# Layer 2's pre-softmax weights formed by one spreading product a head and a VectorE sum, and layer 0's adjacency turned in bf16

## The diff under test

Layer 2's targets' and sources' numbers now come out of the `h2` products as 40 extra columns. VectorE puts them into `ends`, TensorE turns `ends` (step `rows`), ScalarE copies the result to `lr`, and one K=32 product a head with `one_row` (a single one in each column) spreads the targets' row over 128 partitions (step `strips`). VectorE then adds that, the source's number and the mask in one operation for each tile of a head (step `sum`). The steps `pairs`, `scores` and `more` of C go. Stage A's integer adjacency is turned into bf16 instead of f32, and its transposes run in bf16. TURNS is another order.

```diff
-FOUR = (("scores", 0), ("more", 0), ("slope", 0), ("top", 0), ("slope", 1), ("exp", 0), ("top", 1), ("exp", 1),
-        ("scores", 1), ("more", 1), ("slope", 2), ("turn", 0), ("move", 0), ("top", 2), ("slope", 3), ("exp", 2), ("turn", 1), ("move", 1),
+FOUR = (("rows",), ("strips",), ("sum", 0), ("sum", 1), ("edges",), ("slope", 0), ("slope", 1), ("top", 0), ("exp", 0), ("top", 1), ("exp", 1),
+        ("slope", 2), ("slope", 3), ("turn", 0), ("move", 0), ("top", 2), ("exp", 2), ("turn", 1), ("move", 1),
...
-FIRST_STEP = {"A": 0, "B": 23, "C": 28, "D": 16}
+FIRST_STEP = {"A": 0, "B": 22, "C": 27, "D": 16}
-TURNS = ("DACDDADBCADACDBCADAABDDCBDADDBABDDCDADBDDACDCAAACADABDDBACADBDDDADACBCDABCDDCAADACBDCACDAABBDDAAAAAC"
-         "ADCDDCDAADBCADBCCBBACBDACDBCABCACCBDAAADCCAACBBDACCDCAAABACBCCAAACDDDBDACDCCCDDAA")
+TURNS = ("CADADCBDDDADBABABABADDDADDBBDDCDADCBDACCDDDAACACBADCAABDCABDADADACADCCBDADBCACDDABCCDADDDBBADDAAAACA"
+         "CCAADADCCAADCDACDCAAABDCBABDBCDABAAAADCABACCCAABCDDBBCACADDCDABDDACCCCCCDBDBADCA")
...
-        adjf = of("AB", "adjf", [P, NT, N])
+        adjf = {"A": sb("adjf_A", [P, NT, N], BF16), "B": sb("adjf_B", [P, NT, N])}
+        adjT_psum = bank["A"][0][:, 0, :].bitcast(BF16).rearrange("p (t c) -> p t c", t=NT)
...
-                        act.wait_ge(sem("C", "s_psum"), nth("C", "s_psum", at, h + 1))
-                        act.wait_ge(sem("C", "more"), nth("C", "more", at, h + 1))
-                        nc.scalar.activation(ww[:, h], b[h % 2][:], ACT.Relu, scale=SLOPE - 1.0).then_inc(sem("C", "z_slope"), 1)
+                        act.wait_ge(sem("C", "s_sum"), nth("C", "s_sum", at, NT * (h + 1)))
+                        act.wait_ge(sem("C", "edges"), nth("C", "edges", at, 1))
+                        nc.scalar.activation(pr["C"][:, h], ww[:, h], ACT.Relu, scale=SLOPE - 1.0).then_inc(sem("C", "z_slope"), 1)
...
-                                m = nc.tensor.transpose(b[0][:, k, t * P:(t + 1) * P], adjf["A"][:, t, k * P:(k + 1) * P], ident[:])
+                                m = nc.tensor.transpose(adjT_psum[:, k, t * P:(t + 1) * P], adjf["A"][:, t, k * P:(k + 1) * P], identb[:])
...
-                            if s == "C":
-                                for r in range(2):
-                                    for t in range(NT):
-                                        mm(bank["C"][r][:, t, :], identb[:], mask["C"][:, t, :], t == 0, False)
...
-                                    if s == "C":
-                                        m = mm(to, lr[at_rows, 0, t * P:(t + 1) * P], lr[at_rows, 1, :], False, t == NT - 1)
...
-                        for k in range(KT):
-                            m = mm(b[0][:, 0, :], wlr_s[:, k].rearrange("p h d -> p (h d)"), hT["C"][:, k, :], k == 0, k == KT - 1)
-                        m.then_inc(sem("C", "lr_psum"), 1)
...
-                            m = mm(flat(b[t])[:, 0:D + ES], hT["C"][:, k, t * P:(t + 1) * P], wl2_s[:, k, :], k == 0, k == KT - 1)
+                            m = mm(flat(b[t])[:, 0:D + EC], hT["C"][:, k, t * P:(t + 1) * P], wl2_s[:, k, :], k == 0, k == KT - 1)
                         m.then_inc(sem("C", "l2_psum"), 1)
+                    if what == "rows":
+                        pe.wait_ge(sem("C", "h2_ready"), nth("C", "h2_ready", at, 2))
+                        pe.wait_ge(sem("C", "ends_ready"), nth("C", "ends_ready", at, 2))
+                        for t in range(NT):
+                            m = nc.tensor.transpose(b[1][:, 0, t * P:(t + 1) * P], ends[:, t, :], ident[:])
+                        m.then_inc(sem("C", "lr_psum"), 1)
+                    if what == "strips":
+                        pe.wait_ge(sem("C", "lr_ready"), nth("C", "lr_ready", at, 1))
+                        for h in range(H2):
+                            strip = slice(HD * (h % 2), HD * (h % 2 + 1))
+                            mm(b[h % 2][:, h // 2, :], one_row[strip, h // 2, :], lr[strip, :], True, True).then_inc(sem("C", "s_psum"), 1)
...
+                        V.tensor_copy(ends[:, t, :].rearrange("p (r c) -> p r c", c=HD)[:, 0:2, 0:4 * TYPES],
+                                      b[t][:, 1, 0:EC].rearrange("p (r c) -> p r c", r=2)).then_inc(sem("C", "ends_ready"), 1)
+                    if what == "sum":
+                        dve.wait_ge(sem("C", "s_psum"), nth("C", "s_psum", at, H2))
...
+                        for h in (2 * arg[0], 2 * arg[0] + 1):
+                            for t in range(NT):
+                                V.scalar_tensor_tensor(ww[:, h, t, :], b[h % 2][:, h // 2, :], src_of(h, t, 0), mask["C"][:, t, :], ALU.add, ALU.add)\
+                                    .then_inc(sem("C", "s_sum"), 1)
...
-                            V.tensor_tensor_reduce(pr["C"][:, h, t, :], b[h % 2][:, t, :], ww[:, h, t, :],
+                            V.tensor_tensor_reduce(pr["C"][:, h, t, :], ww[:, h, t, :], pr["C"][:, h, t, :],
                                                    -1.0, HUGE, ALU.add, ALU.min, nmax["C"][:, h, t:t + 1]).then_inc(sem("C", "negmax"), 1)
...
-                        V.tensor_scalar(lr[:, 1, :], b[0][:, 0, :], unit[:, 2:3], unit[:, 1:2], ALU.mult, ALU.add).then_inc(sem("C", "lr_ready"), 1)
```

More of the change, by code:

```diff
@@ L33 @@
 EVEN = 0.25 * N * N
-OTHERS = 3 + H2 * (7 * TYPES + 2 * (TYPES - 1))
+OTHERS = H2 * (7 * TYPES + 2 * (TYPES - 1)) + H2 * NT
 ROWS = ["bv", "bo0", "ln1_g", "ln1_b", "b2", "ln2_g", "ln2_b", "l1_bias", "l2_g", "l2_b", "bo3"]
@@ L69 @@
           ("msg",), ("upd",), ("mean", 0), ("mean", 1), ("mean_add", 0), ("mean_add", 1)),
-    "C": (("prepare",), ("stats", "pre"), ("scale", "pre"), ("norm", "pre"), ("relu", "pre"), ("pairs",), ("h2", 0), ("h2", 1), ("edges",),
+    "C": (("prepare",), ("stats", "pre"), ("scale", "pre"), ("norm", "pre"), ("relu", "pre"), ("h2", 0), ("h2", 1),
           *FOUR, ("types_out",), ("types_add",), ("types_mean",), ("types_gain",), ("types_end", 0), ("types_end", 1)),
@@ L90 @@
           "l1_psum": 2, "hm_ready": 1, "upd_ready": 1, "msg_psum": 2, "deg_step": 6, "msg_ready": 2, "xb_ready": 2},
-    "C": {"adj_loaded": 16, "beyond_col": 1, "beyond_flag": 1, "mask_ready": 1, **LN, "lr_psum": 1, "lr_ready": 2, "l2_psum": 2, "h2_ready": 2,
-          "others": OTHERS, "edges": 1, "more": H2, "x_bias": 1, "s_psum": 4, "z_slope": 4, "negmax": 8, "probs": 8, "pT_psum": 4, "pT_ready": 4,
+    "C": {"adj_loaded": 16, "beyond_col": 1, "beyond_flag": 1, "mask_ready": 1, **LN, "count_psum": 1, "l2_psum": 2, "h2_ready": 2, "ends_ready": 2, "lr_psum": 1, "lr_ready": 1,
+          "others": OTHERS, "edges": 1, "x_bias": 1, "s_psum": 4, "s_sum": 8, "z_slope": 4, "negmax": 8, "probs": 8, "pT_psum": 4, "pT_ready": 4,
           "rinv": 1, "pv_done": 2, "ctxT_ready": 1, "c2_ready": 8, "c2_psum": 1, "o2_ready": 1,
@@ L118, in build @@
         wl1_s = sb("wl1_s", [P, KT, 2 * D])
-        wl2_s = sb("wl2_s", [P, KT, D + ES])
+        wl2_s = sb("wl2_s", [P, KT, D + EC])
         ablk_s = sb("ablk_s", [P, KT, EC])
-        wlr_s = sb("wlr_s", [P, KT, H2, HD])
-        unit = sb("unit", [P, 3])
+        unit, one_row = sb("unit", [P, 2]), sb("one_row", [P, 2, P])
         rows_s = sb("rows_s", [P, len(ROWS), D])
@@ L151, in build @@
         spare, beyond_col, beyond_flag = sb("spare", [P, NT, N], BF16), sb("beyond_col", [P, 1]), sb("beyond_flag", [P, 1], I32)
-        lr = sb("lr", [P, 2, N])
-        esd, other = sb("esd", [P, NT, ES]), sb("other", [P, NT, N], BF16)
+        lr = sb("lr", [P, N])
+        ends, other = sb("ends", [P, NT, P]), sb("other", [P, NT, N], BF16)
         xbias = of("CD", "xbias", [P, NT, D])
@@ L181, in row, with src_of @@
             return rows_s[:, ROWS.index(name), :]
+        def src_of(h, t, e):
+            c = HD * (h % 2) + 2 * TYPES * (h // 2) + TYPES + e
+            return ends[:, t, c:c + 1]
         def rowt(name):
@@ L405, in go @@
                         if later(at):
-                            act.wait_ge(sem("C", "lr_psum"), past("C", "lr_psum", at))
+                            act.wait_ge(sem("C", "count_psum"), past("C", "count_psum", at))
                         nc.scalar.activation(spare[:], adji["C"][:], ACT.Square, bias=power[:, 0:1], accum_out=beyond_col[:])\
@@ L457, in go @@
                         nc.scalar.activation(hm[:, :, 0:D], b[1][:], ACT.Copy).then_inc(sem("B", "hm_ready"), 1)
-                    if what == "pairs":
+                    if what == "rows":
                         act.wait_ge(sem("C", "lr_psum"), nth("C", "lr_psum", at, 1))
-                        nc.scalar.activation(lr[:, 0, :], b[0][:, 0, :], ACT.Identity, bias=unit[:, 0:1], scale=unit[:, 1:2]).then_inc(sem("C", "lr_ready"), 1)
+                        nc.scalar.activation(lr[:], b[1][:, 0, :], ACT.Copy).then_inc(sem("C", "lr_ready"), 1)
                     if what == "h2":
                         t = arg[0]
-                        act.wait_ge(sem("C", "l2_psum"), nth("C", "l2_psum", at, t + 1))
```

(93 more changed lines are left out.)

16 lines of the change are left out of this document (6 added, 10 removed).

## The program it belongs to

```python
allowed = (adj > 0) | (jnp.swapaxes(adj, 1, 2) > 0) | eye            # layer 0
...
h = jnp.einsum('bnd,hde->bhne', nodes_embed, W)                      # layer 2
e_src = jnp.einsum('bhne,hte->bhtn', h, a_src)
e_dst = jnp.einsum('bhne,hte->bhtn', h, a_dst)
for t in range(n_types):
    mask = (node_adj == t + 1).astype(h.dtype)[:, None]
    weight = weight + mask * (e_src[:, :, t, :, None] + e_dst[:, :, t, None, :])
weight = jax.nn.leaky_relu(weight, negative_slope=0.01)
weight = jnp.where(node_adj[:, None] == 0, NEG, weight)
attention = jax.nn.softmax(weight, axis=-1)
```

## Baseline

| what | value |
|---|---|
| median of 3 runs | 4434.55 us (4432.88 to 4437.97) |
| profiled execution, its own time | 4434.65 us |
| its span in the profile | 4432.6 us |
| TensorE products busy | 4297.7 us (97%) |
| VectorE busy | 3136.2 us (71%) |
| ScalarE busy | 2819.6 us (64%) |
| GpSimd busy | 1006.5 us (23%) |
| granted TensorE clock, mean | 0.984 |
| chain that ended last | TensorE 89%, VectorE 5%, issue 3%, ScalarE 1% |

### Profiler output for the unedited kernel

One profiled execution on the slowest core, in us unless ns is written; L12 is line 12 of the kernel. 1 busy time (PEld: TensorE's weight loads), 2 busy tenths in 40 slices (PEclk: granted clock), 3 DMA queues, 4 the chain that ended last, 5 costly groups with the idle time before them and its releaser, 6 DMA issues.

```text
span 4432.6 us, 105421 instructions
## 1 busy us (share of the span) xinstructions
PE 4297.7 (97%) x28810; PEld 3355.5 (76%) x28810; DVE 3136.2 (71%) x13319; ACT 2819.6 (64%) x8326; POOL 1006.5 (23%) x974
## 2 busy tenths in 40 slices
PE   5899999999999999999999999999999999999986
PEld 4677777777777777777777777777777777777764
DVE  2667777777777777777777777777777777777763
ACT  2466666666666666666666666666666666666653
POOL 1222222222222222222222222222222222222210
PEclk7999999999999999999999999999999999999997
DMA  2010110110110110110110110110110110110000
GB/s 80 27 33 21 32 35 21 33 35 21 33 35 21 33 35 21 33 35 21 33 35 21 33 35 21 33 35 21 33 35 21 33 35 21 33 35 21 28 20 10
DMA packets 126364, 132.37 MB, mean 30 GB/s; under 512 B 7744, under 2 KB 124480, under 8 KB 125504
## 3 DMA queue, kind: packets, MB, share of 16 engines
q1 hardware_dynamic: 125632, 124.20, 8.7%
HBM read 107.40 MB, written 16.78 MB: 28 GB/s over the span
## 4 chain that ended last, share of the span: by engine, by line
PE 89%; DVE 5%; issue 3%; ACT 1%; POOL 1%; DVEq 0%; DMA 0%; SPq 0%; POOLq 0%; ACTq 0%
PE bank_B L477 27%; PE bank_A L477 17%; PE bank_D L477 17%; PE bank_C L477 9%; PE bank_D L587 5%; PE bank_A L587 5%; PE bank_C L587 3%; PE bank_B L517 1%; PE bank_D L602 1%; PE bank_A L602 1%; PE bank_A L517 1%; DVE pr_C L837 1%; PE bank_C L517 1%; PE bank_C L687 1%; PE bank_A L507 1%
## 5 line engine op out<-in xcount | busy, mean ns | idle before, releaser
L436 ACT ACTIVATE pr_A<-pr_A,nmax_A 128x256 f32<-128x256 f32 x1024 | 508.3, 501 | 113.1 <-DVE nmax_A L781 113.1
L436 ACT ACTIVATE pr_D<-pr_D,nmax_D 128x256 f32<-128x256 f32 x1024 | 507.4, 501 | 2.3 <-DVE nmax_D L781 2.3
L781 DVE CUSTOM_DVE_ANT_0 pr_D<-bank_D,mask_D 128x256 f32<-128x256 f32 x1024 | 373.1, 420 | 174.3 <-PE bank_D L477 171.1
L477 PE MATMUL bank_B<-w_s,ffT 128*128 128x256 f32 x2048 | 490.3, 382 | 0.0
L477 PE MATMUL bank_B<-hT_B,w_s 128*128 128x256 f32 x2048 | 483.2, 384 | 0.0
L781 DVE CUSTOM_DVE_ANT_0 pr_A<-bank_A,mask_A 128x256 f32<-128x256 f32 x1024 | 378.8, 421 | 92.0 <-PE bank_A L477 90.4
L477 PEld LDWEIGHTS bank_B<-w_s,ffT 128*128 128x128 f32 x2048 | 379.0, 190 | 74.4 <-issue 25.9
L477 PEld LDWEIGHTS bank_B<-hT_B,w_s 128*128 128x128 f32 x2048 | 376.2, 191 | 65.3 <-issue 20.9
L441 ACT ACTIVATE pT_D<-bank_D 128x512 f32<-128x512 f32 x512 | 301.8, 589 | 187.4 <-PE bank_D L587 184.1
L319 POOL TENSOR_TENSOR rstd_B<-var_B,power 128x2 f32<-128x2 f32 x192 | 136.2, 710 | 1049.8 <-DVE var_B L731 1049.8
L587 PE MATMUL bank_D<-ident,pr_D 128*128 128x128 f32 x2048 | 310.5, 280 | 32.2 <-issue 12.4
(11 more groups left out here) (166 smaller groups left out, 9388.8 us busy)
## 6 DMA issues: line engine op xcount, KB each, us to landing
adji_A<-adj SPq DMA_DIRECT2D x64, 256.0 KB, 2.7
xin_A<-x SPq DMA_DIRECT2D x64, 256.0 KB, 2.9
adji_B<-adj SPq DMA_DIRECT2D x64, 256.0 KB, 3.7
xin_B<-x SPq DMA_DIRECT2D x64, 256.0 KB, 3.9
adji_C<-adj SPq DMA_DIRECT2D x64, 256.0 KB, 3.9
adji_D<-adj SPq DMA_DIRECT2D x64, 256.0 KB, 3.9
out<-xo SPq DMA_DIRECT2D x64, 256.0 KB, 2.2
w_s<-w SPq DMA_DIRECT2D x2, 1024.0 KB, 8.7
```

The lines of the kernel that those rows point to most:

```text
L436: nc.scalar.activation(pr[s][:, h % GROUP, t, :], pr[s][:, h % GROUP, t, :], ACT.Exp, scale=-1.0, bias=nmax[s][:, h, t:t + 1], accum_out=r ...
L477: return nc.tensor.matmul(o, lhsT, rhs, start=start, stop=stop, **k)
L781: V.tensor_tensor_reduce(pr[s][:, h % GROUP, t, :], b[h % 2][:, t, :], mask[s][:, t, :], -1.0, HUGE, ALU.add, ALU.min, nmax[s][:, h, t:t + ...
```

## Timing with the edit

Run time went down by 0.94%.

The changed kernel takes 4394.44 us (median of 4 runs, 4391.15 to 4396.56) against 4434.99 us (4 runs): ratio 0.9906, 95% interval 0.9893 to 0.9918, so 40.6 us less. The forecast was 4400 us.

What follows compares the result with a forecast made beforehand. TensorE was taken to bound the kernel; per graph, work removed less work put in, about 1.0 us for lost joins and 0.2 of new waits left net 0.7 us, some 46 us in all (1.0%): 4400 us, range 4368 to 4440.

Steps and rivals of the forecast that it cites:

- TensorE sets the time: Whole kernel: TensorE bounds it, busy 275.64 of 277.30 us in a steady stretch; what leaves TensorE should leave the time.
- What leaves TensorE: Taken out per graph: `lr` product 0.87 us, mask records 1.06, layer 2's score pairs 0.97 and about 0.05, bf16 turns perhaps 0.2.
- Two joined pairs before and none after: Scores of layers 3 and 0, and 2 and 0: losing both joins gives back about 1.0 us a graph.
- The strips at 1.0 us: Layer 2's new K=32 products on TensorE: four strips, eight records, add about 1.0 us a graph.
- `h2` and the turn of `ends`: Work added on TensorE per graph: 20 more columns in `h2` products, 0.13 us; two turns of `ends`, at most 0.3.
- New waits of 0.2 us a graph: Layer 2's chain grows by an evacuation, a product and a sum before its weights: 0.2 us a graph of new waits.
- VectorE's load stays short of TensorE: Eight added sums, at most 3.4 us, less one dropped `lr` pass, take VectorE from 73% to about 79% of the time.
- The predicted way to a slower kernel: VectorE, delayed by sums, releases layers 0 and 3 late; TensorE waits 1.5 us a graph more: 4480 us; slower 0.14.
- A new order with other layers' products between: Layer 2's longer chain before its weights lies among other layers' products in the new order; new waits taken as 0.2 us a graph.

## Review

### Why the prediction was right in its sum and wrong in several of its steps

**TensorE sets the time: right.** In steady turns of the kernel before, TensorE was busy 99.4% of the time. The main cause of the outcome is the work taken from it: 2.0 us less busy time in a turn of 66.5 us. With eight of the removed mask products issued again in the changed kernel (all else as it was), the time rose from 4394.4 to 4449.5 us, the turn grew by 1.03 us for 0.99 us of work, and TensorE's idle time stayed. The other work taken out was not put back piece by piece; its share is read from the traces.

**What leaves TensorE: right.** The prediction took out 0.87 us a graph for the product of `hT` that made both rows, 1.06 for the mask products, 0.97 and 0.05 for layer 2's two pairs of scores, and 0.2 for the bf16 turns. The traces have 0.94 for the first, four bf16 turns fell from 0.43 to 0.23 us start to start, and the others come as predicted. Alone on the kernel before, the bf16 turns gave 6 us and not 13.

**"Two joined pairs before and none after" gives back 1.0 us: right about the order, wrong in the cost.** This is the step that failed. The code joins (issues interleaved) two pairs before (layer 3's scores with layer 0's, layer 2's with layer 0's) and none after, as the prediction had it. It took for granted that pairs which the code does not join run one after the other, at 1.0 us for the second. They do not: layer 3's and layer 0's pairs, issued one behind the other on different row strips, took 1.09 us for both, against 1.07 joined. The other join left with layer 2's scores. So the term is 0.02 us and not 1.0.

**The strips at 1.0 us: mis-sized, for the same reason.** They cost 0.3 us: they use row strips 0 and 1, the layer 0 scores behind them use 2 and 3, and the two run together in 1.34 us, where a pair of scores alone takes 0.97 to 1.06. With a feed-forward step put between the turn of `ends` and the strips they interleaved fully, 1.09 us for both. Neither is joined in the code; in these traces it was enough that the two steps follow each other on TensorE and use different strips. Why the strips took 1.34 us directly behind the wait for `lr` and 1.09 without it was not followed up.

The Trainium skill, "TensorE: Matmul & The Clock Gate", "Part 3: Packing small matmuls — row/col tiling", says that products on different row groups of the array run at the same time, and has 3.07 times the speed for four tiles with K=32. The trace of the kernel before agrees: 16 interleaved f32 records of 256 columns on four strips, layer 3's and layer 0's scores, took 1.07 us, and at the 0.216 us that a record over all 128 rows takes in turn (eight in 1.73) they would have taken 3.46, 3.2 times as long.

**`h2` and the turn of `ends`: somewhat low.** The eight wider records and the two turns were to cost up to 0.43 us; start to start `h2` went from 1.86 to 2.17 us, and the turn is two records, about 0.3.

**New waits of 0.2 us a graph: wrong, 1.3.** TensorE's idle time went from 0.42 to 1.72 us a turn: 0.53 for ScalarE's copy of `lr` (no work of TensorE stands between the turn of `ends` and the strips), 0.35 and 0.30 for layer 0's reciprocals and layer 3's maxima, which come late out of VectorE's queue, and the rest mostly in a wait that comes once in each loop of four turns and grew from 1.0 to 1.7 us. So two thirds of the 2.0 us were given back.

**VectorE's load stays short of TensorE: right, and more than that.** It went to 79% of a turn, as predicted, and the eight sums cost no time where they stand: over 32 columns instead of 256 they took 1.8 us a turn from VectorE, and the kernel took 4398.3 us, not less. The predicted way to a slower kernel, TensorE held up by the sums, did not come. What held TensorE was a stretch of VectorE some ten microseconds later: VectorE has waited 1.8 us there for ScalarE's slope and then works for 8 us without a gap. Narrowing one small addition in that stretch from 256 to 32 columns gave 15 us (4379.1 us).

**"A new order with other layers' products between": right, and the order weighs more than was said.** The same operations in the old order took 4679.3 us, of which the lower granted clock (0.965 against 0.983) is at most some 90, by an estimate from these means; with one feed-forward step moved ahead of the strips, 4432.8 us, as slow as the kernel before.

The sum came within 6 us by luck, because the errors cancel: 1.0 for a join whose loss cost nothing and 0.7 too much for the strips, against 1.1 us of waits not foreseen, 0.15 more for `h2` and the turn, and 0.3 between the 2.3 us that left TensorE start to start and the 2.0 by which its busy time fell (likely because the modelled ends of products count as busy ahead of each new wait). Whether another order could win back part of the 1.3 us was not tried; the one move that removed the wait for `lr` cost more elsewhere.

### What to carry to other kernels

Where one engine is busy 99% of steady time, price a change by what leaves that engine, start to start, and then expect that a part comes back as waits of a few tenths of a microsecond a turn: compare busy and idle time per turn, not the totals. Load on another engine matters by stretch, not by sum: 1.8 us less in one place gave nothing, 0.4 us less in another gave 15 us. A new dependence chain needs a new order with it. And before a product on a part of TensorE's rows is priced, look in a trace at what its neighbours on the other rows cost together: here they ran at once whether or not the code interleaved them, and pricing them one by one was the largest error, 1.7 us a graph.

### What the runs showed of the hardware

Products on different row strips ran together, interleaved in the code or not. In TensorE's instruction stream of the changed kernel all four strips' products stand ahead of layer 0's scores. In its trace the scores' first records start at 2325.80 us, and the strips' third product only after 2326.0 (the two records at 2325.84 are the second ones of the first two products); both, 8 and 8 records, are through in 1.34 us instead of about 2.0. Layer 3's and layer 0's pairs did the same: layer 0's first records at 2301.30, layer 3's third product, which stands ahead of them, at 2301.81. The Trainium skill, "TensorE: Matmul & The Clock Gate", "Step-by-step: what each phase is for", says that products stay in program order and only weight loads are pulled ahead; by these records, products on other row strips did start earlier than the stream has them, and the measurement decides.

A turn of 128x128 in bf16 takes half of one in f32, 0.06 against 0.11 us start to start in rows of four (0.23 and 0.43 us). VectorE's sum of a PSUM tile, a column and a bf16 tile over 256 columns took 0.41 us in a row of them; over 32 columns four of them took 0.73 us against 1.66, so by a line through the two an estimated 0.15 us of each does not depend on the width.
